# The residual x enters the experts' mix through an identity matmul on TensorE instead of additions on POOL

**Trace summary.** How to read it: one execution, slowest core, us unless ns; L and a number is a source line. 1 busy time by engine, 2 the same in 40 slices (tenths; PEclk the granted TensorE clock), 3 DMA queues, 4 the chain that set the end, 5 groups by cost and what they waited for, 6 DMA issues and landing times.

```text
span 762.6 us, 6240 instructions
## 1 busy us (share of the span) xinstructions
PE 568.4 (75%) x1994; PEld 398.6 (52%) x1994; DVE 555.8 (73%) x658; ACT 422.8 (55%) x558; POOL 258.5 (34%) x190
## 2 busy tenths in 40 slices
PE   4899878516555666645799499677899677699998
PEld 1343334204444454433676387445687555488886
DVE  6999999679999999966478818769896852612112
ACT  6254253499999999855368715526875532211110
POOL 3975765300000000000459725445885622100000
PEclk9999999857877877877899879877999877799999
DMA  7000100201211111100401100035010000320001
GB/s 278 0 1 1 41 15 1 76 21 46 86 41 42 41 42 43 46 16 0 162 19 28 42 15 14 15 96 180 15 56 14 15 22 33 120 74 1 1 0 56
DMA packets 17969, 34.54 MB, mean 45 GB/s; under 512 B 2640, under 2 KB 2768, under 8 KB 17936
## 3 DMA queue, kind: packets, MB, share of 16 engines
q1 hardware_dynamic: 17936, 34.14, 13.4%
HBM read 25.74 MB, written 8.39 MB: 45 GB/s over the span
## 4 chain that ended last, share of the span: by engine, by line
PE 21%; DVE 9%; issue 8%; POOL 7%; ACT 6%; DVEq 0%; POOLq 0%; ACTq 0%
PE ps_u L1257 7%; PE ps_d L1280 6%; PE ps_g L1257 5%; ACT L1067 3%; POOL den_rounds L1198 1%; DVE s_rounds L1371 1%; POOL idx_pair L1188 1%; DVE s_rounds L1362 1%; POOL den_rounds L1202 1%; DVE ps_u L1352 1%; POOL idx_pair L1180 1%; POOL bits_pair L1194 1%; DVE hl L1358 1%; ACT idx_pair L1074 1%; DVE act_h L1393 1%
## 5 line engine op out<-in xcount | busy, mean ns | idle before, releaser
L1352 DVE TENSOR_TENSOR ps_u<-act_h,ps_u 128x512 f32<-128x512 f32 x33 | 22.9, 695 | 110.7 <-PE ps_u L1257 100.4
L270 POOL TENSOR_TENSOR xl<-base,xh 128x512 fp32r<-128x512 f32 x3 | 4.2, 1437 | 221.8 <-ACT xh L264 221.8
L1107 ACT ACTIVATE hh<-ps_u 128x512 fp32r<-128x512 f32 x33 | 19.7, 597 | 98.5 <-DVE ps_u L1352 98.5
L1067 ACT ACT_TABLE_LOAD x54 | 69.3, 1283 | 6.6 <-PEq L760 5.7
L1113 ACT ACTIVATE act_h<-ps_g 128x512 f32<-128x512 f32 x33 | 19.7, 598 | 84.0 <-PE ps_g L1257 83.8
L175 PE MATMUL ps_u<-xh,wh 128*128 128x512 f32 x36 | 23.4, 650 | 48.1 <-DVE wl L882 48.1
L891 DVE COPY_PREDICATED even_leaves<-bits_pair,odd_leaves 128x3072 f32<-128x3072 uint8 x13 | 46.7, 3590 | 12.3 <-ACT even_leaves L812 12.3
L1257 PE MATMUL ps_g<-xh,wh 128*128 128x512 f32 x108 | 45.0, 416 | 13.4 <-DVE xl L1445 5.1
L1257 PE MATMUL ps_u<-xh,wh 128*128 128x512 f32 x108 | 44.3, 410 | 1.1 <-DVE hl L1358 1.1
L1280 PE MATMUL ps_d<-hh,wh 128*128 128x512 f32 x108 | 44.8, 414 | 0.0
L812 ACT ACTIVATE leaves<-idx_pair,lut_in,lut_d 128x768 f32<-128x768 uint8 x48 | 44.7, 1013 | 0.0
(11 more groups left out here) (292 smaller groups left out, 1780.1 us busy)
## 6 DMA issues: line engine op xcount, KB each, us to landing
idx_pair<-in_idx SPq DMA_DIRECT2D x15, 384.0 KB, 3.0
kb<-in_k SPq DMA_DIRECT2D x16, 256.0 KB, 2.7
idx_sb<-in_idx SPq DMA_DIRECT2D x7, 384.0 KB, 3.0
kb_first<-in_k SPq DMA_DIRECT2D x8, 256.0 KB, 4.6
xb_first<-in_x SPq DMA_DIRECT2D x8, 256.0 KB, 4.8
base_rounds<-in_x SPq DMA_DIRECT2D x8, 256.0 KB, 4.6
xs_rounds<-in_x SPq DMA_DIRECT2D x8, 256.0 KB, 2.9
x_scratch<-base_rounds SPq DMA_DIRECT2D x8, 256.0 KB, 2.0
```

Of the source, the lines that this page charges most:

```text
L1067: nc.scalar.preload_act_table_set(name)
L1107: nc.scalar.activation(hh[j % 2][:, :], ps_u[:, :], ACT.Copy).then_inc(S["h_hi"], 1)
L1352: V.tensor_tensor(ps_u[:, :], act_h, ps_u[:, :], ALU.mult).then_inc(S["h_full"], 1)
```

**Starting point.**

- time, median of 3 (us): 767.36 (765.56 to 771.78)
- profiled execution: time, span (us): 764.35, 762.6
- busy: PE, DVE, ACT, POOL: 75%, 73%, 55%, 34%
- chain that ended last: PE, DVE, issue, POOL, ACT: 21%, 9%, 8%, 7%, 6%
- mean granted TensorE clock: 0.87

**Task.**

```python
# layer 0: a two-way recurrence gated by x, then a routed bias
h   = _L0_cond_ref(x, k, k, w0, u0, cond)
top = top_k(softmax(h @ router_w.T + router_b), 8)
mix = h * sum(top.w) + einsum('tk,tkh->th', top.w, expert_bias[top.idx])
x   = x + mix                                   # x1: the change acts here
# layer 1: the same recurrence gated by x1, then an FFN with looked-up weights
h   = _L1_cond_ref(x, k, k, w1, u1, cond)
x   = x + down(silu(gate(h)) * up(h))
```

**Modification.** TensorE writes x into ps_a with an identity matmul (F32 operands) that opens each mix, and the mix's three matmuls accumulate on it. POOL's additions go, and with them DVE's wait for them; the loads of the third and fourth residual chunk, which reuse two buffers, now wait for the mix and not for the addition.

```diff
             def load_residual(r, c):
                 if c >= 2:
-                    sp.wait_ge(S["mix_half"], CC * r + c - 1)
+                    sp.wait_ge(S["mix_done"], CC * r + c - 1)
...
-            def add_x(r, c):
-                pool.wait_ge(S["weighed"], CC * r + c + 1)
-                pool.wait_ge(S[f"xb_in{c % 2}"], 16 * (2 * r + c // 2 + 1))
-                G.tensor_tensor(base0[:, c, :], base0[:, c, :], xs[c % 2], ALU.add).then_inc(S["mix_half"], 1)
-
...
-                if u < U and i == 7:
-                    for c1 in range(CC):
-                        add_x(r, c1)
...
                     pe.wait_ge(S["x1_ready"], CC * r + c)
-                mix_picked(nc, v, c, ps_a, ph, pl, start=True)
+                pe.wait_ge(S[f"xb_in{c % 2}"], 16 * (2 * r + c // 2 + 1))
+                nc.tensor.matmul(ps_a[:, :], ident[:, :], xs[c % 2], start=True, stop=False)
+                mix_picked(nc, v, c, ps_a, ph, pl, start=False)
...
             def add_mix(r, c):
                 dve.wait_ge(S["mix_done"], CC * r + c + 1)
-                dve.wait_ge(S["mix_half"], CC * r + c + 1)
                 V.tensor_tensor(base0[:, c, :], base0[:, c, :], ps_a[:, :], ALU.add).then_inc(S["x1_ready"], 1)
```

**Forecast.** The prediction took TensorE, holding nearly all of the chain through ps_a at each round's end, as the bound. Matmuls of 9.5 us less 1.5 gave +8 us on the median of 767.4: 775.4 us, range 770.5 to 780.

**After the run.** The edit cost 0.81% of the run time.

| | before | after |
|---|---|---|
| time, median of 20 runs each (us) | 767.89 (764.27 to 771.78) | 774.40 (771.60 to 777.41) |
| ratio, 95% interval | | 1.0081 [1.0066, 1.0096] |
| profiled execution: time, span (us) | 764.35, 762.6 | 773.68, 771.9 |
| POOL busy (us) | 258.5 | 249.1 |
| PE busy (us) | 568.4 | 579.4 |

The kernel became 6.5 us slower by the medians. The page of the kernel after: busy time of each engine, and the chain that ended last by engine.

A forecast was written before the change was run, and what follows sets the result against it.

The forecast's parts named there:

- That TensorE holds the chain, and POOL's additions are not on it: At each round's end through ps_a: TensorE holds the waits; removing eight POOL additions of 1.27 us each gains nothing.
- Nearly all: TensorE's predicted share of the chain of waits at the ends of rounds 0 and 1; no percentage given.
- That the later loads of x land in time: Residual loads for c = 2 and 3, starting after mixes 0 and 1, should land in time, up or down lying between.
- The size of one matmul: Each added F32 matmul of 512 columns ahead of a mix: 0.95 us, or 1.9 for round 1's first two.
- The sum: Over both rounds' ends: 9.5 us added less 1.5 taken off, +8 us on 767.4, giving 775.4 us.
- The first term: Time of the eight added matmuls: 3.8 us in round 0 and 5.7 in round 1, together 9.5 us.
- what comes back: 1.5 us taken off, as work added ahead of the clock's rise leaves less old work at the low level.
- The chances: For the whole kernel: faster by over 1% 0.04, within 1% 0.42, slower by over 1% 0.54.
- The strongest way to no loss: Round 1's clock stays up: matmuls cost 7.6 us, up and down give 4.5 back, 770.5 us; no separate chance given.

**Why the kernel became 6.5 us slower, and where the forecast held.**

**The cause.** The kernel went from 767.9 to 774.4 us, a ratio of 1.0081 [1.0066, 1.0096], because eight F32 matmuls of 512 columns, each 0.95 us at TensorE's full clock and 2.0 at its low one, were put on the chain that ends each round, where one bank passes from matmul to eviction and back. Taken out of the changed kernel, with everything else of the change left in, they leave 768.5 us, and the end of round 1 (on DVE, from the low part of the picked weights to the low part of the next input) takes 39.29 us, as before (39.30), for 44.13 with them. With the four of round 1 alone the kernel took 771.0 us, a little over half of the loss. The ratio without any is 1.0028 [1.0005, 1.0051]; where those 0.3% come from, if they are more than noise, is not shown.

**That TensorE holds the chain, and POOL's additions are not on it:** right. With the additions kept beside the identity matmuls the end of round 1 took 44.03 us, without them 44.13. Taking 9.4 us of work from POOL gained nothing there. "Nearly all" of the chain was put high: the rows of the kernel before give TensorE about 81% of it at round 0's end and 75% at round 1's.

**That the later loads of x land in time:** right. The new waits alone, with neither the matmuls nor POOL's absence, gave a ratio of 0.9996 [0.9976, 1.0017].

**The size of one matmul,** worked out from F32 matmuls of 64 columns as 0.95 us at the full clock and 1.9 at the low: right, measured 0.95 and 2.00. The granted clocks of 0.57 and 0.54 that the prediction names beside the 1.9 are means of their windows and would give 1.7 and 1.8; the 1.9 goes by the low level, half the full clock, which is what both matmuls met. That plain F32 is what makes it dear shows in the trace of a run with an F32R matmul of the same shape in the same place: 0.32 us for 0.96, 3.8 us for 9.9 over the eight, and 40.13 us for 44.13 at the end of round 1. The times of that run do not bear it out as clearly: 772.6 us, a ratio of 1.0060 [1.0035, 1.0084]. Two of its six executions, the traced one among them, took 769.4 and 770.1 us, the others 772.4 to 774.0 at a lower granted clock. So a part of the loss that goes with one more matmul, whatever its type, is not ruled out over the whole kernel. At the full clock F32R matmuls follow each other by 0.23 us, so F32 takes about four times as long. By the Trainium skill, FP8 and Floating Point Precision, TensorE Precision Notes, true FP32 makes four passes through the array; the ratio of 0.95 to 0.23 agrees.

**The sum:** 9.5 us of matmuls less 1.5 that the clock gives back, so 8 us and 775.4; measured 6.5 us and 774.4, inside the range of 770.5 to 780. The first term was 9.9 us (4.0 in round 0, 5.9 in round 1). The step that was mis-sized is what comes back. The traces show 2.2 us of it: 1.07 in round 1, nearly all in the up product (4.33 for 5.33 us), 0.17 in round 0, and 0.98 behind the two rounds, where the products that came next found the clock up earlier (105.6 us from round 1's end to the last instruction became 104.9, the stretch between the rounds 96.11 became 95.86). That leaves 7.7 us, just over the upper end of the interval, 7.4. The two traces as wholes lie 9.3 us apart, and the other 1.6 us stand ahead of round 0's end, where the change does nothing yet. The last microsecond or so stays open: single traces differ by as much in round 0's end, 32.1 or 33.6 us in kernels with no identity matmul, as TensorE's first mix there runs at the full clock or the low one.

**The chances:** a loss of over 1% was called likelier than one within 1%. It was 0.81%. Had the give-back been set at 3 us, the sum would have been on the other side of that line; what tipped it was that term alone.

**The strongest way to no loss,** that added work keeps the clock up in round 1: it did not happen where the change put it. The matmuls came behind idle times of 2.85 and 4.45 us, at the low clock, and first had to run at it themselves. It did happen where the same eight matmuls were put into TensorE's idle time ahead of the transposes of the picked weights, with POOL's additions kept and x mixed in as before: 759.0 us, ratio 0.9903 [0.9887, 0.9918]. So the mechanism was real; the place was wrong for it.

**What to carry to other kernels.**

Moving work from an idle engine to the one that holds the chain costs its duration there, less what the clock gives back (9.9 us of matmuls, 6.5 us of loss here), however small the busy share it adds; look for the engine's name in the chain of waits of that stretch before moving anything onto it. A copy or an addition by an identity matmul is priced by its operands' type: in plain F32 the eight took 9.9 us, in F32R 3.8 in the same places. And on TensorE, place counts twice: behind idle stretches of 2.85 and 4.45 us the added work ran at the low clock here; inside an idle stretch of 6.00 us it cost nothing and left the clock up for what followed.

**What the runs showed of the hardware that was not expected.**

Idle time of TensorE had a price of its own. In round 1 of the kernel before it idled 6.00 us ahead of the transposes of the picked weights, and the up product behind took 4.93 us; with four matmuls (3.59 us) in that idle time and 2.57 us of idling left, it took 2.82, and the next up product 3.01 for 5.33 us. Eight matmuls whose result nobody reads made the kernel about 7.5 us faster, and the mean granted clock in the profiled execution rose from 0.870 to 0.885. The Trainium skill, TensorE: Matmul & The Clock Gate, What's actually happening, says that "the default state is throttled, and activity releases the throttle"; these rows agree.

How long TensorE idles just ahead of a product does not settle its clock by itself. The first mix of round 0 ran at the full clock behind 1.5 us of idling and at the low one behind 2.8, in kernels that do the same work there, and the end of that round took 32.1 or 33.6 us. Yet with the idle time ahead of the transposes filled, the first two mixes of round 1 ran at the full clock behind 2.86 and 4.50 us of idling, where the kernel before ran them at the low one behind 2.84 and 4.45. So something further back counts too; no run here shows what.
